# A four-layer cross-attention kernel: the order of VectorE's work in the gated stage, the first gated scores, spare products, and the opening

**Profile.** How to read it: one execution, slowest core, us unless ns; L and a number is a source line. 1 busy time by engine, 2 the same in 40 slices (tenths; PEclk the granted TensorE clock), 3 DMA queues, 4 the chain that set the end, 5 groups by cost and what they waited for, 6 DMA issues and landing times.

```text
span 441.1 us, 7573 instructions; the slowest of 8 cores (432.7 to 441.1 us)
## 1 busy us (share of the span) xinstructions
PE 412.0 (93%) x2716; PEld 332.7 (75%) x2716; DVE 222.2 (50%) x557; ACT 204.8 (46%) x509; POOL 123.4 (28%) x132
## 2 busy tenths in 40 slices
PE   7889898998999989889999999999999999995996
PEld 7667785866885656657978789888898888883994
DVE  2267983565673334353664445454365546467021
ACT  1368865266774034463444444444242353464251
POOL 5535804232004000044612222322331222225111
PEclk9999999999999985899999999999999999999799
DMA  7567840216401442005182422236264323239400
GB/s 152 165 216 237 282 192 16 82 62 225 159 2 37 155 175 79 1 2 177 27 368 97 159 96 97 95 135 247 97 199 184 105 75 124 68 107 373 169 0 21
DMA packets 9992, 58.01 MB, mean 132 GB/s; under 512 B 1330, under 2 KB 2367, under 8 KB 3940
## 3 DMA queue, kind: packets, MB, share of 16 engines
q1 hardware_dynamic: 9380, 54.75, 35.9%
q10 hardware_dynamic: 576, 2.79, 2.1%
HBM read 57.29 MB, written 0.25 MB: 130 GB/s over the span
## 4 chain that ended last, share of the span: by engine, by line
PE 77%; DVE 8%; DMA 5%; issue 5%; ACT 3%; SPq 1%; POOL 1%; ACTq 0%; DVEq 0%; POOLq 0%
PE bank L950 15%; PE bank L947 12%; PE bank L898 12%; PE bank L1070 7%; PE bank L889 7%; PE bank L1113 5%; PE bank L1057 4%; DMA stage<-w 3%; DMA ctx_raw<-ctxT 2%; PE bank L926 2%; PE bank L1138 2%; PE bank L1085 2%; PE bank L1033 2%; DVE probs L1348 2%; PE bank L924 2%
## 5 line engine op out<-in xcount | busy, mean ns | idle before, releaser
L561 POOL TENSOR_TENSOR w_l<-stage,w_h 128x512 fp32r<-128x512 f32 x71 | 95.7, 1358 | 281.1 <-ACT w_h L674 281.1
L1070 PEld LDWEIGHTS bank<-ident,probs 112*125 112x125 f32 (+1 forms) x336 | 49.6, 181 | 25.9 <-ACT probs L723 8.6
L674 ACT ACTIVATE w_h<-stage 128x512 fp32r<-128x512 f32 x112 | 64.7, 621 | 8.0 <-DMA stage<-w 2.9
L1070 PE MATMUL bank<-ident,probs 112*125 112x112 f32 (+1 forms) x336 | 57.2, 280 | 9.5 <-DVE probs L1366 4.3
L1348 DVE CUSTOM_DVE_ANT_0 probs<-bank,mask_b 112x375 f32<-112x375 f32 x80 | 42.8, 545 | 39.0 <-PE bank L1033 20.4
L898 PEld LDWEIGHTS bank<-xt,raw 128*128 128x128 f32 x480 | 58.5, 199 | 4.3 <-DMA raw<-raw 1.2
L898 PE MATMUL bank<-xt,raw 128*128 128x112 f32 x480 | 59.2, 282 | 1.6 <-DMA raw<-raw 1.0
L723 ACT ACTIVATE probs<-probs,neg_max 112x375 f32<-112x375 f32 x80 | 48.0, 601 | 22.4 <-DVE neg_max L1348 22.0
L727 ACT ACTIVATE probs<-bank,neg_max 112x376 f32<-112x376 f32 x32 | 18.4, 575 | 50.9 <-DVE neg_max L1351 50.9
L947 PE MATMUL bank<-ctx_h,w_l 128*128 128x376 f32 x128 | 35.1, 380 | 0.3 <-DVE k_raw L1437 0.2
L1301 DVE TENSOR_TENSOR w_l<-stage,w_h 128x512 fp32r<-128x512 f32 x41 | 30.8, 790 | 8.4 <-ACT w_h L674 8.4
(11 more groups left out here) (147 smaller groups left out, 633.3 us busy)
## 6 DMA issues: line engine op xcount, KB each, us to landing
stage<-w SPq DMA_DIRECT2D x28, 1024.0 KB, 5.7
raw<-raw SPq DMA_DIRECT2D x19, 1024.0 KB, 9.3
rows_b<-rows ACTq DMA_DIRECT2D x4, 672.0 KB, 4.4
raw<-raw SPq DMA_DIRECT2D x3, 512.0 KB, 6.5
ctx_raw<-ctxT SPq DMA_DIRECT2D x2, 375.0 KB, 10.9
k_raw<-nat SPq DMA_DIRECT2D x1, 750.0 KB
rows_b<-rows SPq DMA_DIRECT2D x1, 672.0 KB, 10.7
raw<-raw SPq DMA_DIRECT2D x2, 256.0 KB, 11.3
```

Of the source, the lines that this page charges most:

```text
L561: pool.tensor_tensor(unit_parts(name)[1][:, c], stage[UNIT[name] % 2][:, c], unit_parts(name)[0][:, c], ALU.subtract).then_inc(w_lo_pool, 1)
L674: act.activation(unit_parts(name)[0][:, c], stage[UNIT[name] % 2][:, c], ACT.Copy).then_inc(w_hi, 1)
L1070: last = pe.transpose(T[G % 2][0:n, c * L:(c + 1) * L], probs[:, G % 4, c * n:(c + 1) * n], ident[0:L, 0:L])
```

**Old kernel.**

| what | value |
|---|---|
| time, median of 3 runs | 440.71 us (439.86 to 442.29) |
| profiled execution, its own time | 442.9 us |
| span of its slowest core (7); of all cores | 441.1 us; 432.7 to 441.1 us |
| busy share: TensorE, VectorE, ScalarE, GpSimd | 93%, 50%, 46%, 28% |
| chain that ended last: TensorE, VectorE, DMA, ScalarE | 77%, 8%, 5%, 3% |

**Reference program.**

```python
# gated layer (L2)
a = _layer_norm(audio_kv, ln_gamma, ln_beta)
Q = (hidden_states @ Wq.T).reshape(B, Tt, HEADS, HEAD_DIM).transpose(0, 2, 1, 3)
K = (a @ Wk.T).reshape(B, Ta, HEADS, HEAD_DIM).transpose(0, 2, 1, 3)
V = (a @ Wv.T).reshape(B, Ta, HEADS, HEAD_DIM).transpose(0, 2, 1, 3)
scores = jnp.einsum('bhtd,bhsd->bhts', Q, K) * scale
scores = jnp.where(mask, scores, jnp.float32(-jnp.inf))
attn = jax.nn.softmax(scores, axis=-1)
out = jnp.einsum('bhts,bhsd->bhtd', attn, V)
out = out.transpose(0, 2, 1, 3).reshape(B, Tt, D)
return hidden_states + jnp.tanh(gate) * (out @ Wo.T)
```

**Change tried.** In the gated stage VectorE normalises a pair of heads and then takes the maxima of the next pair; the maxima and exponentials of the first pair move into the bridge before it, where its scores come after one part of fill work in place of three. The bridge's third and second steps get less room for fills, its last step more. Ahead of the transposes of the last norm TensorE issues 14 spare products. In the opening 8 spare products go and 4 become 2; the second pair of stacked queries goes to bank O in place of T[1], and VectorE copies it after the maximum of a later head. In the second grouped layer the last two query stacks are copied three heads earlier.

```diff
--- before.py
+++ after.py
@@ -52,7 +52,7 @@
 ROOM = {("g0", s): 40 for s in range(6, 32)}
 ROOM |= dict(zip([("b1", k) for k in range(4)], (150, 340, 110, 380)))
 ROOM |= {("g1", s): 40 for s in range(32)} | {("g1", 0): 80}
-ROOM |= dict(zip([("b2", k) for k in range(4)], (220, 460, 220, 420)))
+ROOM |= dict(zip([("b2", k) for k in range(4)], (220, 420, 180, 620)))
 ROOM |= {("m", s): 80 for s in range(16)}
 ROOM |= dict(zip([("b3", k) for k in range(5)], (160, 380, 160, 620, 230)))
 ROOM |= {("w0", s): 350 for s in range(15)}
@@ -352,7 +352,7 @@
 
     bank = [es.enter_context(nc.psum_tensor(f"bank{k}", [P, D], F32)) for k in range(8)]
     SB, T, O, R, A = bank[0:2], bank[2:4], bank[4], bank[5], bank[6:8]
-    K_BANK, Q_BANK = ((SB[0], SB[1], R, O), (R, T[0], T[1], O)), ((T[0], T[1], R, O), (SB[0], SB[1], R, O))
+    K_BANK, Q_BANK = ((SB[0], SB[1], R, O), (R, T[0], T[1], O)), ((T[0], O, R, O), (SB[0], SB[1], R, O))
 
     def sems(names):
         return [es.enter_context(nc.semaphore(n)) for n in names.split()]
@@ -810,8 +810,8 @@
                 if s + 1 < NH:
                     exp(G + 1)
                 probs_turned(G)
-                if s in (5, 6):
-                    stack_queries(i, 2, s - 5)
+                if s in (5 - 3 * i, 6 - 3 * i):
+                    stack_queries(i, 2, s - 5 + 3 * i)
                 if step == ("g0", 2):
                     stack_keys(0, 2)
                 if step in (("g0", 9), ("g0", 10)):
@@ -829,9 +829,6 @@
                     spread_inverse(i)
             elif phase == "m":
                 G = 64 + s
-                if s == 0:
-                    exp(G)
-                    exp(G + 1)
                 if s % 2 == 0 and s + 2 < HEADS2:
                     exp(G + 2)
                     exp(G + 3)
@@ -862,6 +859,8 @@
                     act.wait_ge(mq_ready, 1)
                     act.wait_ge(o_ready, 2 * KVH)
                     act.activation(qm[:], SB[1][:, 0:4 * L], ACT.Copy).then_inc(qm_made, 1)
+                    exp(64)
+                    exp(65)
             elif (phase, s) in (("b3", 2), ("b4", 1), ("f", 1)):
                 rows_turned({"b3": 3, "b4": 4, "f": 5}[phase])
             elif (phase, s) in (("b4", 0), ("f", 0)):
@@ -1004,6 +1003,8 @@
 
             if pairs[0] == 0:
                 pe.wait_ge(kg_lo, i + 1)
+            elif i == 0:
+                pe.wait_ge(stacked_vector, 3)
             for pair in pairs:
                 stack(K_BANK[i][pair][:, 0:KEYS], slice(32 * pair, 32 * pair + 32), (kg_h, kg_l),
                       [slice(c, c + P) for c in PICK_K], k_stack)
@@ -1058,8 +1059,8 @@
 
         def turn(G):
             if G < 64:
-                if G < 2:
-                    pe.wait_ge((stacked_scalar, stacked_vector)[G], 3)
+                if G == 0:
+                    pe.wait_ge(stacked_scalar, 3)
                 pe.wait_ge(exp_done, G + 1)
             else:
                 pe.wait_ge(scaled, G - 63)
@@ -1142,6 +1143,8 @@
 
             for G in range((0, 32, 64, 80, 96, 112)[n] - 2, (0, 32, 64, 80, 96, 112)[n]):
                 pe.wait_ge(*turned_taken(G))
+            if n == 5:
+                keep_busy(T[1], 14)
             if n == 3:
                 pe.wait_ge(mx_done, 1)
             if n == 1:
@@ -1191,11 +1194,10 @@
                     keep_busy(T[0], 6)
                 elif s == 1:
                     first_keys(0)
-                    keep_busy(T[0], 8)
                 elif s == 2:
                     first_keys(1)
                     stack_queries(0, (0, 1))
-                    keep_busy(R, 4)
+                    keep_busy(R, 2)
                     stack_keys(0, (0, 1))
             elif phase in ("g0", "g1"):
                 i = int(phase[1])
@@ -1240,12 +1242,12 @@
                     turn_rows(i + 1)
                 else:
                     queries(i + 1, ("mq",) if i else ("wq", 1), mq_ready if i else q_ready)
-                    fill(step, 0, 3)
+                    fill(step, 0, 3 - 2 * i)
                     if i == 0:
                         stack_queries(1, (0, 1, 2, 3))
                     else:
                         gated_scores(64)
-                    fill(step, 3)
+                    fill(step, 3 - 2 * i)
             elif phase == "m":
                 G = 64 + s
                 if s % 2 == 0 and s + 2 < HEADS2:
@@ -1469,15 +1471,14 @@
                 if s == 0:
                     maximum(G)
                     maximum(G + 1)
-                    if i == 0:
-                        stack_queries(0, 1, 0)
-                        stack_queries(0, 1, 1)
                 if s + 2 < NH:
                     maximum(G + 2)
+                if step in (("g0", 0), ("g0", 1)):
+                    stack_queries(0, 1, s)
                 if s >= 1:
                     probs_turned(G - 1)
-                if s in (5, 6):
-                    stack_queries(i, 3, s - 5)
+                if s in (5 - 3 * i, 6 - 3 * i):
+                    stack_queries(i, 3, s - 5 + 3 * i)
                 if step == ("g0", 2):
                     stack_keys(0, 3)
                 if step == ("g0", 4):
@@ -1518,15 +1519,17 @@
                     queries(1)
                     stack_queries(1, 1, 0)
                     stack_queries(1, 1, 1)
+                else:
+                    maximum(64)
+                    maximum(65)
             elif phase == "m":
                 G = 64 + s
-                if s == 0:
-                    maximum(G)
-                    maximum(G + 1)
-                if s % 2 == 0 and s + 2 < HEADS2:
-                    maximum(G + 2)
-                    maximum(G + 3)
-                normalise(G)
+                if s % 2 == 0:
+                    normalise(G)
+                    normalise(G + 1)
+                    if s + 2 < HEADS2:
+                        maximum(G + 2)
+                        maximum(G + 3)
                 if s == HEADS2 - 1:
                     copy_out(0, 3)
             elif phase in ("w0", "w1"):
```

**Forecast.** TensorE was taken to set the pace (93% of the span), waiting for VectorE where the change acts. Gains of 4, 5 and 1.5 us, with nothing for the opening, made 10.5 of 440.7 us: 430 us, between 423 and 438.

**Outcome.** The kernel now needs 3.6% less time.

The kernel after takes 426.07 us (median of 4 runs, 425.49 to 426.57) against 441.5 us (439.86 to 445.06) of the kernel before, measured beside it: a ratio of 0.964, 95% interval 0.958 to 0.970, 15.4 us less. The profiled execution took 426.57 us with a span of 424.7 us on its slowest core, core 0. All eight cores end between 418.6 and 424.7 us, where they had ended between 432.7 and 441.1. One execution in the experiments (482.88 us, with the old bridge; the four cores of one die had a mean granted clock of 0.81 to 0.83) is left out of its median and ratio.

The account below looks back on a forecast made before the run.

Parts of the forecast that it names:

- The wait in the pairs: Gated stage: TensorE idles 0.76 us ahead of transposes in each of eight pairs, 6.1 us, of which 4 were counted.
- The half clock in the gated stage: Gated stage: three pairs at half clock cost 3 x 1.94 = 5.8 us, of which 5 were counted as gain.
- a denser entry to the stage: Entry of the gated stage: more fill work there should keep the clock up, the reason for counting 5 us.
- The last norm: Last norm: 14 spare products shorten the idle; the 5 us that follow run at 0.54, worth 2.3 us, 1.5 counted.
- The opening: Opening: counted as nothing, since earlier first scores wait for data and the first weight tile lands at 28.4 us.
- The case for the other side: Half clock in the opening without spare products and again in the gated stage, about 445 us; slower had chance 0.08.
- The other moves: Remaining parts of the change: counted as neutral, since fill work drawn forward leaves a later stage.

**Why the prediction was right in its direction and short in its size.**

The prediction was 430 us, 10.5 us less than before; the kernel gained 15.4 us on the median and 16.4 us on the slowest core of the profiled executions (441.1 to 424.7). It had the places and the two costs in the gated stage right, and counted every term too small.

**The main cause** is VectorE's new order in the gated stage: it scales the probabilities of a pair that is ready before it takes the maxima of the next pair. Made alone in the kernel before, it took the time to 430.95 us, a ratio of 0.976 out of the 0.964 of the whole change. It acts twice, on TensorE's wait and through it on the clock.

**The wait in the pairs.** The prediction took 0.76 us of TensorE's idle for each of eight pairs, 6.1 us, and counted 4, because ScalarE would leave little slack. Measured: 6.7 us. With the old order put back in the kernel after, the bridge and the gated stage took 57.8 us on every core in place of 51.1, both at full clock. The discount was wrong: TensorE is busy without a gap from 160 to 180 us in the kernel after, so ScalarE held nothing up there. That the 6.1 us before the discount come so near is partly luck, as two errors in it work against each other. Seven pairs wait and not eight. And the bracketed idle understates the wait: from scores to transposes the first four pairs took 0.91 us more (2.52 against 1.61) and the next three 0.68 to 0.86.

**The half clock in the gated stage.** The prediction took three pairs at 1.94 us each, 5.8 us, and counted 5. Measured: 6.1 us, the difference between the five cores of the kernel before that stayed at half clock longest (64.3 us for bridge and stage) and its two cores that never fell (58.2). Spare products in TensorE's gaps, with the work in its old order, held the clock at 1.00 on all eight cores and made the slowest core's stretch 4.4 us shorter, so the clock had a price of its own. The reason given, a denser entry to the stage, was only half of it. The new bridge (first scores, maxima and exponentials ahead of the stage) keeps the clock up with the old order of VectorE; so does the new order with the old bridge, where TensorE still waits 1.03 us at the entry. Only the two together, a wait at the entry and a wait in each pair behind it, lost the clock, and on six of eight cores. Once lost it did not need further waits to stay lost: on core 7 TensorE's record shows no idle above 0.1 us from 164 to 178 us, and the clock was 0.50 throughout. What brings it back is open. The Trainium skill ("TensorE: Matmul & The Clock Gate", on the clock gate in its Part 1) gives the array two clocks, 1.2 and 2.4 GHz, chosen by how busy it has lately been. On the two levels the trace agrees: the windows read 0.50 or 1.00 wherever no change falls into them; but in the stretch of core 7 just named the lower one stayed while TensorE's record shows it busy.

**The last norm.** Counted 1.5 us, of 2.3 that 5 us at a granted clock of 0.54 offered. Measured: 2.7 us from the transposes of the last norm to the end on the slowest core of before. The 14 spare products keep the clock at 1.00, and the feed-forward's first 96 products take 10.9 us where they took 13.4. Taken away from the kernel after, they cost about 2 us again. The 2.3 us were too little because the window of 5 us was taken for the whole spell: the 5 us ahead of it, in which the transposes and the first of these products stand, have a clock of 0.77.

**The opening.** Counted as nothing, because earlier first scores would wait for data, and nothing it was: the first layer's output product starts at 74.4 us on core 7 before and after, and over the eight cores at 71.2 to 74.6 before and 70.3 to 75.2 after. On core 0 the first scores come at 18.7 us, and TensorE then waits 1.38 us for weights. The feared half clock did come, on three cores, near 20 to 26 us. With the spare products of the opening put back it went, and the time was 426.87 us, ratio 0.966 against 0.964: no difference. The case for the other side, about 445 us from a half clock in the opening and once more in the gated stage, failed in its second half: the gated stage had 1.00 on all eight cores.

**The other moves.** Counted as neutral; on core 7 they gave 0.3 us (new bridge, at full clock), 0.7 us (second grouped layer, 64.7 to 64.0) and 0.3 us behind the gated stage (16.8 to 16.5 to the first wide scores, 187.7 to 187.5 in the wide layers). Which move of the second layer did this was not tried; the earlier query stacks are the only ones of the change that stand inside it.

The terms add up: 6.7 and 6.1 and 2.7 and about 1.3 us make 16.8 against the 16.9 us that core 7 gained.

**What to carry to other kernels.**

When an engine serves two neighbours in order, put what the bottleneck needs next (scaling a pair that has long been ready) ahead of what has yet to arrive (the next pair's scores), and read the gain from start to start, since the idle in brackets understates it. Where the granted clock of the bottleneck falls, price it by a core of the same run that kept it, and count the wait and the clock as two terms: removing the waits may bring back both. Idle that follows from a chain on other engines, such as a norm, can be filled with spare products when dense work stands right behind it.

**What the runs showed of the hardware that was not expected.**

Cores with the same instructions and nearly the same gaps do not fall alike. In the kernel before, TensorE of core 6 was busy 2.32 of 4 us at the entry of the gated stage (156 to 160 us) and kept 1.00; that of core 7 was busy 2.43 of 4 us two microseconds later (158 to 162), had 0.50 from 162 us on, and lost 6.1 us. The Trainium skill ("TensorE: Matmul & The Clock Gate", Part 1) says that the number of a kernel's first products that run at the lower clock varies from run to run. Here the cores of one execution differ, and in mid-kernel. The time is that of the slowest core, so a gap that costs one core its clock is paid by all.

The clock also fell without a long gap: the two waits ahead of it on core 7 of before were 1.03 and 0.76 us. Without the first (old order of VectorE with the new bridge: seven waits of 0.52 to 0.76 us) and without the second (new order with the old bridge) it stayed at 1.00 in the stage on all eight cores.
